# Layer 1's two norms, computed with the expert sums of layer 0, sequence by sequence

**Profile.** The page is one execution under the profiler, slowest core; times in us unless marked ns, Lnnn a source line. Parts: engine busy times, 40 slices in busy tenths (PEclk is TensorE's granted clock), DMA queues, the critical chain, the costliest instruction groups (busy, mean ns, idle before and its releaser), DMA issues. The chain is left out here.

```text
span 4892.3 us, 133231 instructions
## 1 busy us (share of the span) xinstructions
PE 3831.4 (78%) x60442; PEld 2946.7 (60%) x60442; DVE 2650.3 (54%) x4469; ACT 1810.1 (37%) x2917; POOL 1134.5 (23%) x1124
## 2 busy tenths in 40 slices
PE   6888888888888888888899999027777777778732
PEld 4777777777777777777788888013333333333322
DVE  5354453544535445354255555348779778767812
ACT  2324333332333323333356666103443443444411
POOL 2221312223122131322355553520000000000022
PEclk9999999998999999899999999558888888888966
DMA  5340000001000000000154443102112112211221
GB/s 191 125 147 26 25 20 12 20 24 26 12 12 18 11 15 13 14 13 14 38 199 157 150 155 121 43 7 66 40 49 57 53 36 52 61 40 45 64 78 47
DMA packets 200388, 280.49 MB, mean 57 GB/s; under 512 B 84424, under 2 KB 146128, under 8 KB 193424
## 3 DMA queue, kind: packets, MB, share of 16 engines
q1 hardware_dynamic: 133360, 111.23, 8.7%
q0 software_dynamic: 22992, 107.78, 6.7%
q10 hardware_dynamic: 43472, 52.96, 3.2%
HBM read 213.48 MB, written 70.49 MB: 58 GB/s over the span
## 5 line engine op out<-in xcount | busy, mean ns | idle before, releaser
L869 DVE TENSOR_TENSOR sd_z<-psum,sd_z 128x512 f32<-128x512 f32 x320 | 219.1, 689 | 414.9 <-PE psum L737 414.8
L2481 POOL TENSOR_TENSOR at_qs<-at_q,slot_of 128x512 f32<-128x512 f32 x32 | 39.7, 1243 | 1160.5 <-ACT at_q L2366 731.7
L2738 DVE TENSOR_TENSOR_SCAN ss_h<-ss_da,ss_h 128x1024 f32<-128x1024 f32 x128 | 294.8, 2303 | 0.8 <-issue 0.2
L1783 PE MATMUL psum<-e_h,e_mid_w 128*128 128x256 f32 x1248 | 284.3, 381 | 0.9 <-ACT e_h L1827 0.9
L2614 PE MATMUL psum<-ss_h,ident 128*128 128x512 f32 x512 | 275.1, 663 | 12.3 <-DVE ss_h L2742 11.3
L916 POOL TENSOR_TENSOR sd_z<-id,s_up 128x512 f32<-128x512 f32 x64 | 81.4, 1271 | 846.8 <-DVE s_up L875 846.2
L1783 PEld LDWEIGHTS psum<-e_h,e_mid_w 128*128 128x128 f32 x1248 | 238.5, 191 | 34.4 <-ACT e_h L1827 1.7
L737 PE MATMUL psum<-sd_z,s_do 64*64 64x64 f32 x6144 | 226.1, 229 | 27.5 <-ACT s_do L818 26.8
L737 PEld LDWEIGHTS psum<-sd_z,s_do 64*64 64x64 f32 x6144 | 208.2, 144 | 64.0 <-issue 35.0
L737 PE MATMUL psum<-s_low,s_up 64*64 64x64 f32 x6144 | 224.8, 224 | 26.1 <-DVE sd_z L869 22.1
L2405 ACT ACTIVATE at_pt<-psum 128x512 f32<-128x512 f32 x320 | 165.2, 602 | 186.4 <-PE psum L2333 186.3
(11 more groups left out here) (472 smaller groups left out, 9864.6 us busy)
## 6 DMA issues: line engine op xcount, KB each, us to landing
ss_rows<-bc_scratch SPq DMA_DIRECT2D x128, 512.0 KB, 4.9
answered<-ce_zeros ACTq DMA_DIRECT2D x19, 1024.0 KB, 5.2
routed<-ce_zeros ACTq DMA_DIRECT2D x16, 1024.0 KB, 9.2
st_eg<-gate_scratch SPq DMA_DIRECT2D x128, 128.0 KB, 5.2
table_mid<-in_t_mid ACTq DMA_DIRECT2D x4, 1536.0 KB, 8.0
m_w<-in_m_w SPq DMA_DIRECT2D x2, 2048.0 KB, 10.5
table_down<-in_t_down ACTq DMA_DIRECT2D x1, 2560.0 KB, 11.6
g_x<-in_x SPq DMA_DIRECT2D x8, 256.0 KB, 5.9
```

Of the source, the lines that this page charges most:

```text
L869: dve.tensor_tensor(d.z[:, :, :], bank[:, :].rearrange("p (a t) -> p a t", a=NP), d.z[:, :, :], ALU.add).then_inc(T.dve.give(r, name), 1)
L1783: t = pe.matmul(part[m], X.mid(j, m), X.h1[:, j, :], start=(j == 0), stop=(j == FB - 1))
L2738: dve.tensor_tensor_scan(flat, flat2(Z.da[n % 2][:, :, :]), flat, 0.0, ALU.mult, ALU.add).then_inc(sig(f"s{n}"), 1)
```

**Starting point.**

| what | value |
|---|---|
| time, median of 3 | 4895.51 us (4891.92 to 4896.4) |
| the profiled execution: time, span | 4894.07 us, 4892.3 us |
| mean granted TensorE clock | 0.883 of full speed |
| busy share of the span: PE, DVE, ACT, POOL | 78%, 54%, 37%, 23% |
| 3100 to 3167 us (sums): PE, DVE, ACT, POOL busy | 0, 23.5, 4.1, 48.0 us of 67 |
| 3200 to 3300 us (norms, mostly): PE, DVE, ACT, POOL busy | 29.0, 49.7, 7.0, 23.2 us of 100 |
| granted clock in 3200 to 3300 us | 0.51 |

**Reference program.**

```python
# layer 0: y is a token's two weighted expert answers plus its normed row xn
y = jnp.einsum('eth,te->th', out_e, w) + x          # x is xn here; w is zero but for two experts
g = _silu(y)
x = x + s * g
# layer 1
xn = _layernorm(x, axis=-1)                         # first norm, no gain or bias
...                                                 # attention and state space take xn, with a norm of their own
feat = xn.reshape(-1, D)
norm = layer_norm(feat, ln_g, ln_b)                 # second norm, of the first norm's output
scores = norm @ centroids.T                         # balanced assignment to 8 experts follows
```

**Change tried.** The classes and functions of the two stages are replaced by one stage. Per sequence it gathers, sums, takes one set of statistics of x, and makes from them both norms: with v the variance of x and e the norm's epsilon, the first norm scales by (v + e)^-0.5 and the second, straight from x, by (v (1 + e) + e^2)^-0.5. DVE applies the norms of a sequence one round later, between the sums and the residual of the next sequence; PE, ACT and the copy of the scores follow in that or the round behind. Gain and bias move from DVE to ACT. POOL issues the gathers two sequences ahead, behind the powers of each sequence. Three small weights are loaded before the expert tiles, and the wait of all engines for the norms is gone, a fence at the stage's end standing before the loads of layer 1.

```diff
-def sums_pool(C, R, Y, answered):
...
-def norms1_dve(C, R, N):
...
+def between_pool(C, R, Y, answered):
...
+    gathers(0)
+    gathers(1)
+    for b in range(NB):
+        var, v = Y.var[b % 2], Y.mv[b % 2][:, :, 1]
+        pool.wait_ge(*Y.dve.at(b, f"v{CH - 1}"))
+        if b >= 2:
+            pool.wait_ge(*Y.dve.at(b - 1, f"n{CH - 1}"))
+        pool.tensor_scalar(var[:, 0, :], v, LN_EPS, None, ALU.add).then_inc(Y.pool.give(b, "v0"), 1)
+        pool.tensor_scalar(var[:, 1, :], v, 1.0 + LN_EPS, LN_EPS * LN_EPS, ALU.mult, ALU.add).then_inc(Y.pool.give(b, "v1"), 1)
+        pool.wait_ge(*Y.pool.at(b, "v1"))
+        pool.tensor_tensor(Y.rstd[b % 2][:, :, :], var[:, :, :], w["minus_half"][:, :].unsqueeze(1).to_broadcast([P, 2, CH]),
+                           ALU.pow).then_inc(Y.pool.give(b, "rs"), 1)
+        if b + 2 < NB:
+            gathers(b + 2)
...
+def between_act(C, L, Y, loaded):
...
+    for b in range(NB + 1):
+        if b < NB:
+            act.wait_ge(*Y.dve.at(b, f"b{CH - 1}"))
+            act.activation(Y.acc[b % 2][:, :, :], Y.acc[b % 2][:, :, :], ACT.Silu).then_inc(Y.act.give(b, "silu"), 1)
+        if b:
+            bank = C.bank[6 + (b - 1) % 2]
+            act.wait_ge(*Y.pe.at(b - 1, "tr"))
+            act.activation(L.xhat_chan[:, (b - 1) * S:b * S], bank[:, :], ACT.Copy).then_inc(Y.act.give(b, "xh"), 1)
...
+            act.activation(Y.n_chan[(b - 1) % 2], bank[:, :], ACT.Identity, scale=w["m_ln_g"][:, 0:1],
+                           bias=w["m_ln_b"][:, 0:1]).then_inc(Y.act.give(b, "nc"), 1)
...
+def between_pe(C, Y, loaded):
...
+def between_dve(C, R, L, Y):
     dve = C.nc.vector
+    for b in range(NB + 2):
         blocks = slice(b * CH, (b + 1) * CH)
...
+        if b < NB:
...
+            dve.wait_ge(Y.got[b % 2].sem, 16 * 2 * CH * (b // 2 + 1))
...
+        if 0 < b <= NB:
+            n = (b - 1) % 2
+            dve.wait_ge(*Y.pool.at(b - 1, "rs"))
+            if b >= 3:
+                dve.wait_ge(*Y.pe.at(b - 3, "tr"))
+            for c in range(CH):
+                t = (b - 1) * CH + c
+                dve.tensor_scalar(L.xn1[:, t, :], C.x_tok[:, t, :], Y.mv[n][:, c, 0:1], Y.rstd[n][:, 0, c:c + 1],
+                                  ALU.subtract, ALU.mult).then_inc(Y.dve.give(b, f"x{c}"), 1)
+                dve.tensor_scalar(Y.n_tok[n][:, c, :], C.x_tok[:, t, :], Y.mv[n][:, c, 0:1], Y.rstd[n][:, 1, c:c + 1],
+                                  ALU.subtract, ALU.mult).then_inc(Y.dve.give(b, f"n{c}"), 1)
+        if b < NB:
+            stats, mv = Y.stats[b % 2], Y.mv[b % 2]
+            dve.wait_ge(*Y.act.at(b, "silu"))
+            dve.tensor_tensor(acc, acc, C.s0[:, blocks, :], ALU.mult).then_inc(Y.dve.give(b, "mul"), 1)
...
+            dve.tensor_tensor(C.x_tok[:, blocks, :], C.x_tok[:, blocks, :], acc, ALU.add).then_inc(Y.dve.give(b, "out"), 1)
...
+                dve.bn_stats(stats[:, c, :], C.x_tok[:, t, :]).then_inc(Y.dve.give(b, f"s{c}"), 1)
...
+                dve.bn_aggr(mv[:, c, :], stats[:, c, :]).then_inc(Y.dve.give(b, f"v{c}"), 1)
+        if b >= 2:
+            dve.wait_ge(*Y.pe.at(b - 1, "ct"))
+            dve.tensor_copy(L.scores[:, :, (b - 2) * CH:(b - 1) * CH],
+                            C.bank[6 + b % 2][:, 0:CH * E].rearrange("p (c e) -> p e c", c=CH)).then_inc(Y.dve.give(b, "sc"), 1)
...
+    fence(C, Y.dve.at(NB + 1, "sc"), Y.act.at(NB, "nc"))
...
     for engine in (nc.tensor, nc.scalar, nc.vector, nc.gpsimd):
         engine.wait_ge(*loaded)
         engine.wait_ge(*prepared)
-    norms1_pe(C, R, N)
-    norms1_act(C, R, N)
-    norms1_dve(C, R, N)
-    norms1_pool(C, N)
-    normed = N.dve.at(NB - 1, "sc")
-    nc.tensor.wait_ge(*normed)
-    nc.scalar.wait_ge(*normed)
-    nc.vector.wait_ge(*normed)
```

More of the change, by code:

```diff
@@ L1944, in tiles_pool @@
                         weights(X, i + 1, X.down_w, t_down, X.down_in)
[L1947 to L1956, removed]
@@ L1959, in sums_pool, with __init__ @@
-def sums_pool(C, R, Y, answered):
[L1960 to L1963, removed]
+class Between:
+    def __init__(self, C, X, xn):
+        self.xn = xn
+        self.rows = [x.h1[:, :, :].rearrange("p m t -> p (m t)").rearrange("p (k h) -> p k h", h=H) for x in X[:2]]
+        self.acc = [x.hid[:, 0:2, :].rearrange("p m t -> p (m t)").rearrange("p (c h) -> p c h", h=H) for x in X[:2]]
+        self.n_tok = [x.pre[:, 0:2, :].rearrange("p m t -> p (m t)").rearrange("p (c h) -> p c h", h=H) for x in X[:2]]
+        self.n_chan = [x.pre[:, 2:4, :].rearrange("p m t -> p (m t)") for x in X[:2]]
+        self.stats, self.mv, self.var, self.rstd = ([C.sb(f"y{n}_{name}", shape) for n in range(2)] for name, shape in (
+            ("stats", [P, CH, 6]), ("mv", [P, CH, 2]), ("var", [P, 2, CH]), ("rstd", [P, 2, CH])))
+        self.got = [C.loads(f"y{n}_got") for n in range(2)]
+        apply = sum([[f"x{c}", f"n{c}"] for c in range(CH)], [])
+        self.dve = C.steps("y_vectors", rounds=[
+            ([f"a{c}" for c in range(CH)] + [f"b{c}" for c in range(CH)] if b < NB else []) + (apply if 0 < b <= NB else [])
+            + (["mul", "out"] + sum([[f"s{c}", f"v{c}"] for c in range(CH)], []) if b < NB else []) + (["sc"] if b >= 2 else [])
+            for b in range(NB + 2)])
+        self.act = C.steps("y_activations", rounds=[(["silu"] if b < NB else []) + (["xh", "nc"] if b else []) for b in range(NB + 1)])
+        self.pool = C.steps("y_powers", ["v0", "v1", "rs"])
+        self.pe = C.steps("y_matmuls", rounds=[(["tr"] if b < NB else []) + (["ct"] if b else []) for b in range(NB + 1)])
@@ L1964, in sums_pool, with gathers @@
+def between_pool(C, R, Y, answered):
+    pool, w = C.nc.gpsimd, C.w
+    def gathers(b):
+        if b >= 2:
+            pool.wait_ge(*Y.dve.at(b - 2, f"b{CH - 1}"))
         for k in range(2):
@@ L1966, in sums_pool @@
                 t = b * CH + c
[L1967 to L1977, removed]
@@ L1980, in sums_dve @@
-def sums_dve(C, R, Y):
+                pool.indirect_dma_start(out=Y.rows[b % 2][:, k * CH + c, :], out_offset=None, in_=answered,
+                                        in_offset=bass.IndirectOffsetOnAxis(ap=R.slot[:, k, t:t + 1], axis=0)).then_inc(*Y.got[b % 2].up())
+    gathers(0)
[12 more added lines that the diff above has]
+            gathers(b + 2)
@@ new lines, in between_act @@
+def between_act(C, L, Y, loaded):
+    act, w = C.nc.scalar, C.w
+    act.wait_ge(*loaded)
+    for b in range(NB + 1):
[7 more added lines that the diff above has]
+            if b >= 3:
+                act.wait_ge(*Y.pe.at(b - 2, "ct"))
+            act.activation(Y.n_chan[(b - 1) % 2], bank[:, :], ACT.Identity, scale=w["m_ln_g"][:, 0:1],
+                           bias=w["m_ln_b"][:, 0:1]).then_inc(Y.act.give(b, "nc"), 1)
@@ new lines, in between_pe @@
+def between_pe(C, Y, loaded):
+    pe, w = C.nc.tensor, C.w
+    pe.wait_ge(*loaded)
+    for b in range(NB + 1):
+        if b < NB:
+            pe.wait_ge(*Y.dve.at(b + 1, f"n{CH - 1}"))
+            if b >= 2:
+                pe.wait_ge(*Y.dve.at(b, "sc"))
+            for c in range(CH):
+                t = pe.transpose(C.bank[6 + b % 2][:, c * P:(c + 1) * P], Y.n_tok[b % 2][:, c, :], w["ident"][:, :])
+            t.then_inc(Y.pe.give(b, "tr"), 1)
+        if b:
+            pe.wait_ge(*Y.act.at(b, "nc"))
+            for c in range(CH):
+                t = pe.matmul(C.bank[6 + (b - 1) % 2][:, c * E:(c + 1) * E], Y.n_chan[(b - 1) % 2][:, c * P:(c + 1) * P], w["centroids"][:, :],
+                              start=True, stop=True)
+            t.then_inc(Y.pe.give(b, "ct"), 1)
@@ L1981, in sums_dve @@
+def between_dve(C, R, L, Y):
     dve = C.nc.vector
-    for r, b in enumerate(range(Y.n, NB, 2)):
+    for b in range(NB + 2):
         blocks = slice(b * CH, (b + 1) * CH)
[L1984 to L2000, removed]
@@ L2003, in layer0_mixture @@
-def layer0_mixture(C, R, x_in, tables, routed, answered, xn_dram):
+        if b < NB:
+            rows, acc = Y.rows[b % 2], Y.acc[b % 2]
+            dve.wait_ge(Y.got[b % 2].sem, 16 * 2 * CH * (b // 2 + 1))
+            if b >= 2:
+                dve.wait_ge(*Y.dve.at(b - 2, "out"))
+            for c in range(CH):
+                t = b * CH + c
+                dve.scalar_tensor_tensor(out=acc[:, c, :], in0=rows[:, c, :], scalar=R.weight[:, 0, t:t + 1], in1=Y.xn[:, t, :],
+                                         op0=ALU.mult, op1=ALU.add).then_inc(Y.dve.give(b, f"a{c}"), 1)
+            for c in range(CH):
+                t = b * CH + c
+                dve.wait_ge(*Y.dve.at(b, f"a{c}"))
+                dve.scalar_tensor_tensor(out=acc[:, c, :], in0=rows[:, CH + c, :], scalar=R.weight[:, 1, t:t + 1], in1=acc[:, c, :],
+                                         op0=ALU.mult, op1=ALU.add).then_inc(Y.dve.give(b, f"b{c}"), 1)
@@ new lines, in between_dve @@
+        if b < NB:
+            stats, mv = Y.stats[b % 2], Y.mv[b % 2]
+            dve.wait_ge(*Y.act.at(b, "silu"))
```

(43 more changed lines are left out.)

**After the run.** Change in run time: -1.4%.

The changed kernel took 4828.2 us (median; 4822.2 to 4841.7) beside 4896.0 us for the kernel before on the same chip: a ratio of 0.9864, with a 95% interval from 0.984 to 0.9888. The profiled execution took 4827.84 us, with a span of 4826.1 us instead of 4892.3; the granted TensorE clock was 0.885 instead of 0.883 of full speed.

The account below looks back on a forecast made before the run. The prediction took POOL's queue of gathers and powers as the merged stage's limit, at 12.6 us a round. The block starting 77 us sooner, less 2 us given back for POOL's clearing, led to 4820 us, range 4808 to 4835.

Parts of the forecast that it names:

- main term: Sums and norms stage: norms laid over POOL's gathers let the block behind start near 3217 instead of 3294, 77 us sooner.
- The step that POOL's queue would set the length of a round: Merged stage: 8 gathers at 10.2 us plus 2.4 us of powers and small operations on POOL make 12.6 us a round.
- its own work, forecast at 8 us a round: DVE in the merged stage: sums, both norm applications and one set of statistics take about 8 us, fitting under 12.6 us.
- The step that put the end of the stage together: Last gather issued at 3177.5, then 6.4, about 2.5 and some 9.5 us; stage ends near 3196, weights 21 us more.
- what POOL's clearing of the attention's tiles gives back at the start of the block: Start of layer 1's block: POOL's clearing, so far hidden at the norms' end, now meets it and costs 2 us.
- The strongest way to a slower kernel: Merged stage: POOL and DVE wait and disturb each other's memory access, rounds over 26 us, about 4940 us; chance of slower 0.02.

**Why the prediction was right in its main term and 8 us off in a small one.**

The prediction was 4820 us with a range of 4808 to 4835; the kernel took 4828.2 us, 67.7 us less than before.

The main cause of the gain is that the norms, which ran alone for 102 us behind the expert sums as one chain from engine to engine, now run under POOL's issue of the gathers. POOL issues a gather every 1.25 us as before; with the norms' powers between them, its queue takes 96.3 us for all 64 instead of 81.3. The time from the first gather to the start of layer 1's block fell from 212.4 to 135.8 us. When only the statistics were shared and the norms stayed in a stage of their own, it fell to 196.8 us and the kernel by 15.6 us (4884.8 beside 4900.4). In that run the norms themselves took 18.2 us less. So sharing the statistics is worth 16 to 18 of the 76.7 us, and the overlap, with what else came with it, about 60.

The step that POOL's queue would set the length of a round, at 12.6 us, was right. Rounds took 12.75 us on average: 8 gathers at 1.25 us, 0.43 us of small operations, a pow of 1.68 us and 0.4 us between them make 12.5 us, and in three of six rounds a slow gather added 0.5. With the pow done twice, 1.7 us more on POOL, the round grew to 14.1 us and the stage by 11.3 us. With the statistics doubled instead, 1.6 us more on DVE in each of the eight rounds, the stage grew by 3.1 us. DVE has its slack because it waits 5 us in a round for the gathers to land; its own work, forecast at 8 us a round, was 7.2.

The step that put the end of the stage together came out: 95.9 us until the last gather was issued were forecast and 96.3 measured, 18.4 us from there to the last scores against 18.1, and 21 us of loading and preparing weights against 21.4. The 18.4 us were in part lucky. The last sequence's statistics were forecast to begin 8.9 us behind the last gather and began after 7.2, and the norm round behind them took 10.8 us, not 9.5. The loading stays as exposed as it was: a fence still stands ahead of it, and the first load was issued right behind the last scores.

The term that was mis-sized is what POOL's clearing of the attention's tiles gives back at the start of the block. The prediction gave it 2 us, without working this out; the start of the block grew by 8.2. The clearing itself is 5.4 us of POOL, and before the change it ran in the shadow of the last norm. What the prediction did not see stands behind it in POOL's queue: the all-reduce over partitions that the selection's thresholds need. It started 5.5 us after the last clearing before the change and 5.65 us after it now, although now its input had been ready for 9.9 us by then. So clearing and that gap together put the all-reduce 11.2 us behind the block's first activation instead of 2.1. The q slots, the queries in the form in which PE needs them for the scores and POOL's next work, came at 18.4 us instead of 10.1. PE waited for them and the first maximum of the scores for PE, and so it came at 23.1 us instead of 14.9. DVE sat idle 10.4 us for the all-reduce too, but its work behind that was done before the q slots were, so this wait was not the last to end. With the clearing put ahead of POOL's wait for the weights, where POOL had 28 us with nothing to do, the all-reduce started 0.3 us after its input was made, and the first maximum of the scores came 13.5 us after the block's start instead of 23.1. That run shows that the place of the clearing is the cause, and that the granted clock or anything later in the block is not. What the gap of 5.5 us itself is stays open. The 7 to 8 us between the all-reduce and the q slots are there in every trace, and no run put the q slots ahead of the all-reduce.

The strongest way to a slower kernel, that POOL and DVE wait for each other in each round at over 26 us a round, did not appear. POOL waited for DVE 0.2 us at a time in the steady part. Its price was also not what the forecast's own sum gives: 26 us in each of the six steady rounds would make about 4900 us, and 4940 would need some 33 us a round.

What is left of the difference is small: the first gather came 1.6 us later than before, and the part behind the first maximum took 0.7 us more. Neither can be told from noise: between two kernels whose program is the same up to that point, the kernel before and the one with only the statistics shared, the first gather moved by 10.6 us. Runs of the changed kernel themselves spread over 20 us.

**What to carry to other kernels.**

When two stages follow each other and one is held by a single queue while the other is a chain with all engines mostly idle, work out one round of the merged stage for each engine: here the fullest queue's round and the chain of the last item at the end gave the time, and 13 us more work on another engine cost 3.1. Sharing work inside the chain was the smaller prize.

Then look at what ran unnoticed beside the end of the stage that is taken away. Set-up work in an in-order queue, here POOL's clearing, moves onto the start of the next stage and holds up everything behind it in that queue; put it ahead of the wait, where that engine idles.

**What the hardware showed that was not expected.**

The all-reduce over partitions on POOL never started sooner than 5.5 us after POOL's last ordinary operation, though its input was ready before that: 5.53 us in the kernel before, 5.79 with only the statistics shared, 5.65 in the changed kernel, 5.77 and 5.67 with the pow or the statistics doubled. Where the clearing had been moved ahead and POOL had then been idle for 17 us, it started 0.3 us after its input. Behind it, the next ordinary operation came 6.9 to 7.7 us later in every trace. The profile shows no instruction in either gap. The Trainium skill, page "GPSIMD Engine Reference", section "Instruction dispatch", says that the first call to a freshly loaded kernel pays a load of code of about 6 us with no visible instruction in the profile. The 5.5 to 5.8 us of these traces agree with that in size and in being invisible; that they are such a load was not tested.

A gather whose issue began 0.04 to 0.08 us behind the start of the residual's addition on DVE, which reads two tiles, took 1.43 to 1.47 us instead of 0.94, in all 17 cases of the six traces. One that began 0.02 us ahead of such an addition was not slowed. The timeline of the kernel after shows both:

```profile
3122.03 0.94 POOL L1981 DMA_INDIRECT e_h<-answered,r_slot  x1 [0.30 <-issue]
3122.05 0.69 DVE L2069 TENSOR_TENSOR x_tok<-x_tok,e_hid 128x512 f32<-128x512 f32 x1
...
3134.49 0.69 DVE L2069 TENSOR_TENSOR x_tok<-x_tok,e_hid 128x512 f32<-128x512 f32 x1
3134.54 1.46 POOL L1981 DMA_INDIRECT e_h<-answered,r_slot  x1 [0.30 <-issue]
```

The multiplication ahead of the addition does the same. In the kernel before, a gather that began 0.15 us into it took 1.35 us:

```profile
3105.28 0.69 DVE L1998 TENSOR_TENSOR e_hid<-e_hid,s 128x512 f32<-128x512 f32 x1
...
3105.43 1.35 POOL L1967 DMA_INDIRECT e_h<-answered,r_slot  x1 [0.31 <-issue]
```

Others that began 0.22 and 0.42 us into it took 1.28 and 1.09 us. So in these traces a gather begun inside one of DVE's two-tile operations ended 1.50 to 1.52 us after that operation's start, wherever in its first 0.57 us it had begun. What the two engines contend for was not tested.

How often this happens depends on how the two queues happen to lie: gathers of over 1.3 us were 1 of 64 before the change, 3 after it, 6 with the clearing moved, 7 with the statistics doubled, 1 with the pow doubled and none with only the statistics shared. A round with one took 13.0 us instead of 12.5. The doubled pow had none in its six steady rounds, so these grew by 1.35 us each on average, where rounds without a slow gather grew by 1.6. With the statistics doubled, all six rounds had one and took 13.0 us. That is 1.5 us over the six, the part of the growth that the last sequence does not explain. With the clearing moved, three more slow gathers than in the changed kernel account for its stage being 1.4 us longer.
